# Threshold search of a fused two-layer kernel: two weight units quantised before it, ten in six pieces each, and a second VectorE mark in every fourth half

## What was changed

Units 0 and 1 are loaded ahead of x and quantised before the search, in buffers of their own. The moments of x move into halves 0 to 3, their variance into half 4, the scale factors into half 8. The other ten units have six pieces each, one after each of the halves 4 to 63. In every fourth half ScalarE marks six tiles and VectorE two. Two small key updates use another instruction. Units 2 to 5 are loaded before the zeros of the slot rows are stored.

```diff
@@ -24,7 +24,6 @@
 EPS = 1e-5
 HALF = NT // 2
 HALVES = 64
-ACT_MARKS = 7
 RAWS = 6
 QK_SCALE = float(HD) ** -0.5
 SIM_SCALE = 1.0 / (float(DC // 4) ** 0.5 * 4)
@@ -119,8 +118,10 @@
         cfloat = cbits.bitcast(F32)
         cnt = R3[:, 5700 + 16 * 8:5716 + 16 * 8]
         bit = R3[:, 5844:5876].bitcast(I32)
+        minus = R3[:, 5944:5952]
         ident_2 = R3[:, 5880:5944].bitcast(BF16)
-        marks = R3[:, 6144:8192].bitcast(BF16)
+        marks_f = R3[:, 6144:8192]
+        marks = marks_f.bitcast(BF16)
         A = R1[:, 0:8192]
         SIM = R1[:, 0:8192]
         SIG = R1[:, 8192:16384]
@@ -129,13 +130,15 @@
         WGU = R2[:, 0:8192].bitcast(BF16)
         WDT = R2[:, 8192:12288].bitcast(BF16)
 
-        wy = R3[:, 0:UNIT]
-        wc = R3[:, UNIT:2 * UNIT]
-        wb = R3[:, 2 * UNIT:2 * UNIT + UNIT // 2].bitcast(BF16)
-        wam = R3[:, 5120:5184]
-        wpow = R3[:, 5184:5248]
-        wsc = R3[:, 5248:5312]
-        wri = R3[:, 5376:5440]
+        EARLY = 2
+
+        def unit_space(u):
+            if u < EARLY:
+                return (R2[:, 8708:10756], marks_f, (R2[:, 10756:11780] if u else R3[:, 2 * UNIT:2 * UNIT + UNIT // 2]).bitcast(BF16),
+                        *(R2[:, 11780 + 64 * n:11844 + 64 * n] for n in range(4)))
+            return (R3[:, 0:UNIT], R3[:, UNIT:2 * UNIT], R3[:, 2 * UNIT:2 * UNIT + UNIT // 2].bitcast(BF16),
+                    R3[:, 5120:5184], R3[:, 5184:5248], R3[:, 5248:5312], R3[:, 5376:5440])
+
         bz = R1[:, 8192:8704]
         bzq = R1[:, 8704:8832].bitcast(F8)
         bzc = R1[:, 9216:9472].bitcast(BF16)
@@ -279,6 +282,7 @@
             sp.dma_start(par[:, 0:2], g_xattn.partition_broadcast(P)).then_inc(par_in, 16)
             sp.dma_start(par[:, 2:4], g_ffn.partition_broadcast(P)).then_inc(par_in, 16)
             sp.dma_start(par[:, 4:5], gamma_raw.partition_broadcast(P)).then_inc(par_in, 16)
+            sp_weights(sp, 0, 2)
             for b in range(NB):
                 sp.dma_start(X[:, b * TPB * D:(b + 1) * TPB * D].rearrange("p (t d) -> p t d", t=TPB),
                              x[b].rearrange("(t p) d -> p t d", p=P)).then_inc(x_in, 16)
@@ -418,18 +422,30 @@
             similarity(NB - 2)
             similarity(NB - 1)
 
+        WEIGHTS_AT, PIECES = 4, 6
+        TURN_AT = [1, 3] + [min(WEIGHTS_AT + PIECES * u + PIECES, HALVES - 1) for u in range(10)]
+
+        def act_tiles(h):
+            return HALF - 2 if h % 4 == 3 else HALF - 1
+
+        def act_marks(h):
+            return sum(act_tiles(k) for k in range(h))
+
+        def dve_marks(h):
+            return h * HALF - act_marks(h)
+
         def act_search(act):
             act.wait_ge(sim_sb, NT)
             for h in range(HALVES):
                 act.wait_ge(cand_ready, h + 1)
-                for j in range(ACT_MARKS):
+                for j in range(act_tiles(h)):
                     tile = h % 2 * HALF + j
                     if j % 4 == 0 and h:
                         act.wait_ge(fold_ps, 2 * h - 1 + j // 4)
                     nc.scalar.activation(marks[:, j * S:(j + 1) * S], SIM[:, tile * S:(tile + 1) * S], ACT.Sign,
                                          bias=cfloat[:, tile:tile + 1], scale=-1.0).then_inc(marked, 1)
-                if h >= 6 and (h - 6) % 5 == 0 and (h - 6) // 5 < 11:
-                    act_weights(act, (h - 6) // 5)
+                if h - 1 in TURN_AT:
+                    act_weights(act, TURN_AT.index(h - 1))
             act_weights(act, 11)
             act.wait_ge(raw_used, 12)
             with act.Fori(0, NT) as t:
@@ -453,26 +469,30 @@
 
                 for q in range(2):
                     if h < HALVES:
-                        pe.wait_ge(marked, h * ACT_MARKS + (ACT_MARKS if q else 4))
+                        pe.wait_ge(marked, act_marks(h + 1) if q else act_marks(h) + 4)
                         if q:
-                            pe.wait_ge(marked_dve, h + 1)
+                            pe.wait_ge(marked_dve, dve_marks(h + 1))
                     else:
-                        pe.wait_ge(marked_dve, HALVES + (h - HALVES) * HALF + 4 * q + 4)
+                        pe.wait_ge(marked_dve, dve_marks(HALVES) + (h - HALVES) * HALF + 4 * q + 4)
                     if q and h < HALVES:
-                        fold((7, 8), ident_2)
-                        mm = fold((4, 7), ident_b[:])
+                        fold((act_tiles(h), 8), ident_2)
+                        mm = fold((4, act_tiles(h)), ident_b[:])
                     else:
                         mm = fold((4 * q, 4 * q + 4), ident_b[:])
                     mm.then_inc(fold_ps, 1)
-                if h >= 5 and h % 5 == 0 and h <= 60:
-                    pe_weights(pe, h // 5 - 1)
+                if h in TURN_AT:
+                    pe_weights(pe, TURN_AT.index(h))
 
         def dve_a(v):
-            v.wait_ge(x_in, 64)
-            with v.Fori(0, NT) as t:
-                dve_moments(v, t)
-            dve_ln_var(v, 0, 0)
-            dve_ln_scale(v, 0)
+            nc.vector.memset(key, -2 ** 31).then_inc(bit_step, 1)
+            nc.vector.memset(one, 1).then_inc(bit_step, 1)
+            nc.vector.memset(cbits, 0).then_inc(bit_step, 1)
+            nc.vector.memset(minus, -1.0).then_inc(bit_step, 1)
+            for n in range(32):
+                nc.vector.memset(bit[:, n:n + 1], -2 ** 31 if n == 0 else 2 ** (31 - n)).then_inc(bit_step, 1)
+            for u in range(EARLY):
+                for k in range(PIECES):
+                    dve_weights(v, u, k)
             v.wait_ge(tg_ready, 2)
 
             nc.vector.tensor_scalar(coef[:, 2:3], tg[:, 4:5], -1.0, 1.0, ALU.mult, ALU.add).then_inc(coef_ready, 1)
@@ -480,21 +500,12 @@
             v.wait_ge(coef_ready, 1)
             nc.vector.tensor_scalar(coef[:, 0:1], coef[:, 2:3], tg[:, 0:1], None, ALU.mult).then_inc(coef_ready, 1)
             v.wait_ge(coef_ready, 3)
-            v.wait_ge(ln_ready, 1)
-            nc.vector.tensor_scalar(s1, rstd[:], coef[:, 0:1], 1.0, ALU.mult, ALU.add).then_inc(coef_ready, 1)
-            nc.vector.tensor_scalar(s2, nmr[:], coef[:, 0:1], None, ALU.mult).then_inc(coef_ready, 1)
-            nc.vector.memset(key, -2 ** 31).then_inc(bit_step, 1)
-            nc.vector.memset(one, 1).then_inc(bit_step, 1)
-            nc.vector.memset(cbits, 0).then_inc(bit_step, 1)
-            for n in range(32):
-                nc.vector.memset(bit[:, n:n + 1], -2 ** 31 if n == 0 else 2 ** (31 - n)).then_inc(bit_step, 1)
-            v.wait_ge(bit_step, 35)
+            v.wait_ge(wb_ready, EARLY)
+            v.wait_ge(bit_step, 36)
             v.wait_ge(id_ready, 2)
             v.wait_ge(sim_sb, NT)
             nc.vector.tensor_scalar(ident_2, ident_b[:], 2.0, None, ALU.mult).then_inc(bit_step, 1)
-            v.wait_ge(bit_step, 36)
+            v.wait_ge(bit_step, 37)
             nc.vector.tensor_copy(gone, key).then_inc(cand_ready, 2)
 
             def tally(h):
@@ -504,18 +515,19 @@
                 v.wait_ge(tallied, h + 1)
 
             def mark(h):
-                t = h % 2 * HALF + HALF - 1
                 v.wait_ge(cand_ready, h + 1)
                 if h:
                     v.wait_ge(fold_ps, 2 * h)
-                nc.vector.tensor_scalar(marks[:, (HALF - 1) * S:], SIM[:, t * S:(t + 1) * S], cfloat[:, t:t + 1], 0.5,
-                                        ALU.is_lt, ALU.subtract).then_inc(marked_dve, 1)
+                for j in range(act_tiles(h), HALF):
+                    t = h % 2 * HALF + j
+                    nc.vector.tensor_scalar(marks[:, j * S:(j + 1) * S], SIM[:, t * S:(t + 1) * S], cfloat[:, t:t + 1], 0.5,
+                                            ALU.is_lt, ALU.subtract).then_inc(marked_dve, 1)
 
             def search(h):
                 n, g = h // 2, slice(h % 2 * HALF, h % 2 * HALF + HALF)
                 tally(h)
-                nc.vector.tensor_scalar(keep[:, g], cnt[:, g], float(S - 2 * TOPK), -1.0, ALU.is_le,
-                                        ALU.mult).then_inc(keep_step, 1)
+                nc.vector.scalar_tensor_tensor(out=keep[:, g], in0=cnt[:, g], scalar=float(S - 2 * TOPK), in1=minus,
+                                               op0=ALU.is_le, op1=ALU.mult).then_inc(keep_step, 1)
                 v.wait_ge(keep_step, h + 1)
                 if n == 0:
                     nc.vector.scalar_tensor_tensor(out=key[:, g], in0=keep[:, g], scalar=bit[:, 0:1], in1=key[:, g],
@@ -537,21 +549,36 @@
                                                op0=ALU.bitwise_and, op1=ALU.bitwise_xor).then_inc(key_step, 1)
                 v.wait_ge(key_step, h + 5)
                 if n < 30:
-                    nc.vector.tensor_scalar(near[:, g], key[:, g], bit[:, n + 2:n + 3], None,
+                    nc.vector.tensor_tensor(near[:, g], key[:, g], bit[:, n + 2:n + 3].broadcast_to([P, HALF]),
                                             ALU.bitwise_xor).then_inc(near_step, 1)
                 elif n == 30:
```

(47 more changed lines are left out.)

## The program it belongs to

```python
h = ctx_512                                    # 4 x 512 x 128
Q, K = (h @ Wq.T), (h @ Wk.T)                  # 4 heads of 32
sim = einsum('bhnd,bhmd->bnm', Q, K) / (sqrt(32) * 4)      # 4 x 512 x 512
threshold = top_k(sim, 153)[0][:, :, -1:]      # the 153rd largest of each row
A = sigmoid(sim) * (sim >= threshold)
A = (A + swapaxes(A, -1, -2)) * 0.5
x = x + tanh(g_xattn[0]) * ((1 - gamma) * layernorm(x) + gamma * A)
# first feed-forward: w_gate, w_up (2048 x 512) and w_down (512 x 2048) are used
# after block quantisation: blocks of 32, shared power of two, 4-bit floats up to 6
x = x + tanh(g_ffn[0]) * mx_ffn(layernorm(x), quant(w_gate), quant(w_up), quant(w_down))
# second layer: 16-head attention over ctx_512, then a top-2 mixture of 8 experts
```

## Baseline

| | |
|---|---|
| median of 3 runs | 1776.29 us (1775.36 to 1776.71) |
| profiled execution: time / span | 1775.91 / 1774.0 us |
| busy in the span: TensorE, VectorE, ScalarE, GpSimd | 1459.5, 1030.4, 1016.8, 767.9 us |
| busy in 150 to 300 us (search): TensorE, VectorE, ScalarE | 96.4, 145.4, 147.4 of 150 us |
| ScalarE's marks (line 429) | 448, 278.9 us busy, 10.8 us idle before them |
| VectorE's marks of the search (line 511) | 64, 30.2 us busy, 10.9 us idle before them |
| granted TensorE clock in 150 to 300 us | 0.76 |
| traffic in the first of 40 slices (44 us each) | 336 GB/s |

### One profiled run, no edit

The page is one execution under the profiler, slowest core; times in us unless marked ns, Lnnn a source line. Parts: engine busy times, 40 slices in busy tenths (PEclk is TensorE's granted clock), DMA queues, the critical chain, the costliest instruction groups (busy, mean ns, idle before and its releaser), DMA issues. The chain is left out here.

```text
span 1774.0 us, 30923 instructions
## 1 busy us (share of the span) xinstructions
PE 1459.5 (82%) x10394; PEld 771.0 (43%) x10395; DVE 1030.4 (58%) x1689; ACT 1016.8 (57%) x1551; POOL 767.9 (43%) x717
## 2 busy tenths in 40 slices
PE   6666666686999869999997207999999999999994
PEld 2444544462444424444443103444444444444442
DVE  3899999797999778888864723060550502360000
ACT  4999999934666547777774403444444444444441
POOL 3000000015667528888884354354444544453342
PEclk9678777788999969999997658999999999999997
DMA  9411100000000000000002464151643422431113
GB/s 336 160 30 43 48 25 1 31 1 1 1 1 1 1 1 3 3 3 3 3 3 89 165 265 153 31 159 43 177 120 81 133 68 62 139 106 27 32 25 107
DMA packets 49259, 118.86 MB, mean 67 GB/s; under 512 B 5536, under 2 KB 5792, under 8 KB 48576
## 3 DMA queue, kind: packets, MB, share of 16 engines
q1 hardware_dynamic: 34832, 88.53, 14.5%
q0 software_dynamic: 8176, 18.65, 5.4%
q10 hardware_dynamic: 6144, 10.28, 2.0%
HBM read 84.21 MB, written 37.43 MB: 69 GB/s over the span
## 5 line engine op out<-in xcount | busy, mean ns | idle before, releaser
L1633 PE MATMUL PS<-R 128*128 (+1 forms) x1872 | 432.9, 381 | 9.1 <-issue 7.9
L429 ACT ACTIVATE R<-R 128x512 bf16<-128x512 f32 x448 | 278.9, 709 | 10.8 <-PE PS L449 5.0
L1787 DVE TENSOR_SCALAR R<-wring 128x1024 f16<-128x1024 f32 x56 | 60.3, 1088 | 384.0 <-PE PS L1656 350.9
L1633 PEld LDWEIGHTS PS<-R 128*128 128x128 f16 x1872 | 179.3, 98 | 218.3 <-issue 20.2
L449 PE MATMUL PS<-R,ident_b 128*128 128x256 bf16 (+1 forms) x1056 | 171.8, 325 | 85.1 <-ACT R L429 81.2
L1823 POOL TENSOR_TENSOR R<-R 128x512 f32<-128x512 f32 x78 | 114.5, 1468 | 293.4 <-ACT R L1731 182.2
L1656 PE MATMUL PS<-R 128*128 (+1 forms) x936 | 214.8, 379 | 1.2 <-ACT R L1743 1.2
L1047 DVE TENSOR_REDUCE R<-PS 128x1 f32<-128x512 f32 x256 | 166.6, 685 | 45.5 <-PE PS L1229 42.9
L1025 POOL TENSOR_TENSOR R<-R 128x512 f32<-128x512 f32 x128 | 166.6, 1301 | 28.5 <-ACT R L1152 12.7
L1152 ACT ACTIVATE R<-PS 128x512 f32<-128x512 f32 x256 | 144.4, 598 | 41.3 <-PE PS L1243 40.8
L449 PEld LDWEIGHTS PS<-R,ident_b 128*128 128x128 bf16 x1056 | 116.2, 122 | 118.0 <-ACT R L429 91.5
(11 more groups left out here) (267 smaller groups left out, 2478.0 us busy)
## 6 DMA issues: line engine op xcount, KB each, us to landing
wring<-in_L_ffn_w_kernel_dram SPq DMA_DIRECT2D x48, 512.0 KB
slot_rows<-R SPq DMA_DIRECT2D x1, 10023.0 KB, 40.4
R<-slot_rows ACTq DMA_DIRECT2D x39, 257.0 KB, 2.7
R<-in_L_ffn_w_kernel_dram SPq DMA_DIRECT2D x16, 512.0 KB, 5.9
wring<-in_L_ffn_wo_kernel_dram SPq DMA_DIRECT2D x16, 512.0 KB
R<-in_L_ffn_wo_kernel_dram SPq DMA_DIRECT2D x16, 512.0 KB, 4.6
X<-in_x_dram SPq DMA_DIRECT2D x4, 1024.0 KB, 9.1
R<-in_L_ffn_w_up_dram SPq DMA_DIRECT2D x4, 1024.0 KB, 10.2
```

Of the source, the lines that this page charges most:

```text
L429: nc.scalar.activation(marks[:, j * S:(j + 1) * S], SIM[:, tile * S:(tile + 1) * S], ACT.Sign, bias=cfloat[:, tile:tile + 1], scale=-1.0). ...
L1633: mm = nc.tensor.matmul(bank[2 * half + g], ZT[n][:, (4 * pz + k) * P:(4 * pz + k + 1) * P], weights(place, at), start=(i % 12 == 0), stop ...
```

## On the chip

The edit hardly moved the run time (-0.34%).

The changed kernel takes 1770.06 us, median of nine runs (1768.80 to 1772.19), beside 1776.29 us for the kernel before (nine runs, 1772.60 to 1777.93). The ratio is 0.9966, 95% interval 0.9958 to 0.9975: 0.34% or 6.2 us less. The profiled execution of the changed kernel took 1768.80 us, the one of the kernel before 1775.91 us; the spans are 1767.0 and 1774.0 us.

The account below looks back on a forecast made before the run. ScalarE and VectorE were taken to bound the search together. Changes of -9.5 us in the search, +2 at the start and +2.3 at the end summed to -5 us, giving 1771.5 us, between 1766.5 and 1776.5.

Parts of the forecast that it names:

- The search: Threshold search: ScalarE loses 16 marks, 9.9 us, and VectorE sheds more than it gets, so 9 to 10 us shorter.
- The balance: Search after the change, six halves a weight unit: ScalarE needs 4.49 us a half, VectorE 4.39, with pieces about equally long.
- The start: Before the search: VectorE must first do two weight units of 14.6 us, so it begins 1.5 to 2.5 us late.
- The end: After the search: the last weight piece, 2.3 us, follows the last half instead of lying four halves before it.
- The way to the other side: Search: VectorE's two marks and full pieces make halves wait, plus the late start: about 1782 us; chance of slower 0.11.

## Afterwards

### Why the prediction was right

The forecast was 1771.5 us, between 1766.5 and 1776.5, as -9.5 us in the search, +2 at the start and +2.3 at the end. Measured were 1770.06 us beside 1776.29, ratio 0.9966 (0.9958 to 0.9975).

**The main cause.** The threshold search got shorter by 11.9 us (308.7 to 296.9 us in the profiled executions). Of this, 8.5 us lie behind the first four of its 64 halves (a half decides one bit for half of the tiles); there both engines that pace it, ScalarE and VectorE, were lightened together: VectorE's weight work lies in six halves a unit instead of five, and ScalarE gave up 16 of its 448 marks. Neither does it alone. With VectorE's relief but without the second marks the kernel took 1776.43 us, ratio 0.9996 (0.9987 to 1.0006); that part of the search was 3.3 us shorter, and the later start and longer end ate up nearly all of the gain. With the second marks alone in the kernel before it took 1783.96 us, ratio 1.0043 (1.0027 to 1.0058), and that part was 2.9 us longer. The other 3.3 us were gained in the first four halves, where a weight unit that came late had been in the way and the moments of x now stand.

**The search, forecast at 9 to 10 us, gave 11.9.** The step was: ScalarE's 16 marks of 0.62 us, 9.9 us, set the gain, and VectorE sheds more than it gets. The direction was right, the reason half right, and that the number came out near is partly luck. The forecast's own figures have VectorE, at 23.93 us for five halves, above ScalarE at 23.5, so ScalarE was no pure pacer: it waited 9.3 us in the search. Relieving VectorE alone cut its waits to 5.0 us and the search by 5.7; the second marks then took some 6 us more, not 9.9, as they brought waits back (8.1 us). Behind the first four halves the gain was 8.5 us, below the forecast. The first four halves, in which the forecast saw hardly any gain, made up for it: from VectorE's first mark to the fifth half's count it took 25.26 us instead of 28.59. There, before, VectorE had waited 1.06 us for a weight unit and ScalarE then 1.63 us for VectorE; in the changed kernel moments of x stand in place of the pieces. All five kernels with two units quantised ahead took 24.9 to 26.5 us for this stretch, and the former order with the second marks 29.3. So the search was sized 2.4 us too low in all, and as one engine's saved work where it was two engines' in turns.

That the relief hangs on the spread over all halves and not on its sum is shown by cutting the ten units into five pieces over fifty halves, with all else as changed: 1782.18 us, ratio 1.0030 (1.0019 to 1.0042), the search 15.8 us longer than in the changed kernel.

**The balance, forecast at 4.49 us a half for ScalarE and 4.39 for VectorE.** A unit in the middle of the search took 26.94 us for six halves, 4.49, but over all ten units the mean was 27.6 us, 4.60 a half: the engines also wait for each other, which the forecast put at nothing. That the two lie close was borne out: a second VectorE mark in every second half, with 16 marks less still for ScalarE, left the time at 1769.60 us. And VectorE's idle time in the search, 16 us of which 5.7 lie at its very start, is no reserve: with about 0.06 us more in each half, by the two key updates in their former instructions, the kernel took 1772.99 us, 2.5 to 2.9 more, if only just clear of the noise. In the trace now VectorE, now ScalarE waits for TensorE's sums; that what one engine saves in an easy half isn't kept for a hard one is the reading of this, and no run isolates it.

**The start, forecast 1.5 to 2.5 us later.** The first mark came 2.11 us later (43.08 against 40.97). The first unit had landed by 11.78 us (forecast 11.5), and the two units took until 42.2, some 15.2 us each. The forecast's own terms, 11.5 and twice 14.6 us, give 40.7 and so a start only about 1 us later; that the stated range held is luck.

**The end, forecast +2.3 us.** It came to +3.5 us. The last piece put +2.20 us between the last count and the final key steps. Two things were not foreseen. The last unit's transposes and copies now come after the last half too: ScalarE waited 6.57 us for them and its sigmoids ended later against the search. So did its casts for the second layer's attention keys, which TensorE transposes before it adds the masked sigmoids, and VectorE's first sum into x waited 2.73 us; the stretch before it grew by 2.69 us. On the other side two short steps on the threshold keys took 0.17 us each where they had taken 1.17 and 0.43 beside GpSimd instructions, which with a tenth elsewhere gave 1.4 us.

**The way to the other side**, that second marks and full pieces make each half wait for the other engine, is real: it is what happened to the second marks in the kernel before, 7 us slower, of which 4.4 lie in the part that the change touches. It did not win in the changed kernel, since the six pieces had first made the room: with five pieces a unit and the second marks the time was 1782.18 us.

**What stays open.** The granted TensorE clock in 150 to 300 us was 0.76 before and 0.81 after. A share of the shorter search may lie in quicker sums; no run holds the clock still. It isn't the main cause: sixteen runs of the kernel before whose mean granted clock was 0.909 to 0.912 took 1774.94 to 1778.65 us, and the five runs of the changed kernel in the same band 1769.91 to 1772.19, on average 5.7 us less. And VectorE's relief alone shortened the search by 5.7 us with the clock in 150 to 300 us at 0.77. What the moments of x in the first halves cost or gave was not tried by itself. One cost shows in the trace: GpSimd now scales x during the search, from 90.14 to 107.19 us, and there three halves took 17.1 us; the same three took 14.6 us twelve halves later and 14.1 another twelve later. That is an estimate of 2.5 to 3 us that the search still holds. Nor was the earlier loading of units 2 to 5 tried by itself.

### What to carry to other kernels

Where two engines work in a loop and each waits for the other once a turn, compare their work turn by turn and not as sums. Here work taken from one of them paid only as far as the other had been relieved, and side work cut into pieces for all the turns did better than the same work in fewer, larger pieces. Read a turn's length from the whole loop and not from one turn: here one unit gave 4.49 us a half and the mean was 4.60. Count what is pushed out of the loop at both ends against the gain: here about 4 us at the start and in the last piece, and 2.7 us in a wait behind work that had been hidden, with 1.4 us back.

### What the runs showed of the hardware

Short VectorE instructions took longer beside a GpSimd instruction, some of them until it ended. In the kernel before, a step on 128 x 16 integers took 1.17 us from 361.22 on, beside a GpSimd product from 361.21 to 362.36; the same step took 0.17 us in the changed kernel, where the product began 2.4 us after the step. A second step in the same place took 0.43 us instead of 0.17. At the start of the search, in the kernel before, a copy and a mark ran beside GpSimd's scaling of x:

```profile
34.85 12.24 POOL L609 TENSOR_SCALAR X<-X,R 128x512 f32<-128x512 f32 x16 [1.04 <-DVE R L485]
...
40.31 0.62 DVE L498 COPY R<-R 128x16 int32<-128x16 int32 x1
40.97 0.97 DVE L511 TENSOR_SCALAR R<-R 128x512 bf16<-128x512 f32 x1
```

In the changed kernel, where GpSimd is idle there, the copy took 0.17 and the mark 0.49 us (42.87 and 43.08 us in VectorE's timeline above). The copy ended 0.03 us after one of the GpSimd instructions (40.13 to 40.90 us); the mark ended in the midst of one, so for it only the longer time is shown. GpSimd pays too: its 16 scalings took 12.24 us there, and 17.05 us in the changed kernel, beside VectorE's work in the search. The Trainium skill, in "SBUF — State Buffer", section "Who interferes with whom", says that VectorE and GpSimd share a pair of ports as an exclusive lock, and that VectorE instructions with two inputs in SBUF, and copies and tensor_scalar in some modes, contend for it. The trace agrees: the step with two inputs ended 0.03 us after GpSimd's product did.
